# Attention scores of all five blocks by transposed rows and two TensorE products a graph

**Profiler page.** One profiled execution on the slowest core, in us unless ns is written; L12 is line 12 of the kernel. 1 busy time (PEld: TensorE's weight loads), 2 busy tenths in 40 slices (PEclk: granted clock), 3 DMA queues, 4 the chain that ended last, 5 costly groups with the idle time before them and its releaser, 6 DMA issues.

```text
span 154.4 us, 2929 instructions; the slowest of 8 cores (152.1 to 154.4 us)
## 1 busy us (share of the span) xinstructions
PE 136.2 (88%) x939; PEld 127.6 (83%) x939; DVE 108.5 (70%) x453; ACT 80.0 (52%) x158; POOL 44.6 (29%) x77
## 2 busy tenths in 40 slices
PE   0157839699999999999999999999999999999990
PEld 0046728599999999899879889998899999999990
DVE  0464989993998999996998676799384675243262
ACT  3006446237598746794473574839827332636500
POOL 5220954762222772032635303021232010000000
PEclk9999999999999999999999999999999999999999
DMA  3585991000000010000100000001000000110001
GB/s 82 134 251 141 278 279 31 0 0 4 0 4 4 2 34 0 0 4 0 51 2 4 0 0 0 0 4 54 18 0 0 4 0 0 39 33 0 0 0 51
DMA packets 9294, 5.83 MB, mean 38 GB/s; under 512 B 944, under 2 KB 8768, under 8 KB 9280
## 3 DMA queue, kind: packets, MB, share of 16 engines
q1 hardware_dynamic: 8992, 5.46, 12.6%
q10 hardware_dynamic: 288, 0.20, 0.8%
HBM read 4.60 MB, written 1.05 MB: 37 GB/s over the span
## 4 chain that ended last, share of the span: by engine, by line
PE 60%; DVE 16%; issue 8%; DMA 5%; SPq 5%; POOL 3%; ACT 1%; DVEq 0%; POOLq 0%; ACTq 0%
PE y_bank L736 31%; PE hid_bank L765 8%; PE hid_bank L766 8%; PE hid_bank L771 8%; DMA b_rows<-L_ffn_b_dram 5%; DVE acc L521 2%; PE bank_a L849 2%; DVE score L600 2%; SPq L287 1%; DVE x_norm L527 1%; PE bank_a L775 1%; DVE y_norm L527 1%; SPq L286 1%; DVE st_h L507 1%; POOL xn_lo L406 1%
## 5 line engine op out<-in xcount | busy, mean ns | idle before, releaser
L434 ACT ACTIVATE hid<-hid_bank,b_sb 128x384 f32<-128x384 f32 (+2 forms) x80 | 45.8, 604 | 32.8 <-PE hid_bank L771 32.5
L736 PE MATMUL y_bank<-W_sb,hid 128*128 128x128 f32 x512 | 62.1, 276 | 0.2 <-DVE acc L521 0.2
L736 PEld LDWEIGHTS y_bank<-W_sb,hid 128*128 128x128 f32 x512 | 60.2, 192 | 1.0 <-issue 0.5
L521 DVE SCALAR_TENSOR_TENSOR acc<-y_bank,gate,acc 128x128 f32<-128x128 f32 x128 | 36.6, 344 | 20.1 <-PE y_bank L736 19.8
L765 PE MATMUL hid_bank<-xn_hi,W_lo 128*128 128x384 f32 (+2 forms) x80 | 31.0, 388 | 0.0
L766 PE MATMUL hid_bank<-xn_hi,W_hi 128*128 128x384 f32 (+2 forms) x80 | 28.8, 360 | 0.0
L771 PE MATMUL hid_bank<-xn_lo,W_hi 128*128 128x384 f32 (+2 forms) x80 | 27.8, 358 | 0.0
L771 PEld LDWEIGHTS hid_bank<-xn_lo,W_hi 128*128 128x128 f32 x80 | 15.7, 198 | 1.5
L766 PEld LDWEIGHTS hid_bank<-xn_hi,W_hi 128*128 128x128 f32 x80 | 16.0, 200 | 1.0
L765 PEld LDWEIGHTS hid_bank<-xn_hi,W_lo 128*128 128x128 f32 x80 | 15.9, 199 | 1.0
L406 POOL TENSOR_TENSOR xn_lo<-xn,xn_hi 128x384 fp32r<-128x384 f32 (+2 forms) x5 | 5.3, 1053 | 16.9 <-ACT xn L493 16.9
(11 more groups left out here) (106 smaller groups left out, 177.0 us busy)
## 6 DMA issues: line engine op xcount, KB each, us to landing
W_sb<-L_ffn_W_dram SPq DMA_DIRECT2D x1, 1024.0 KB, 11.6
x_in<-x_dram SPq DMA_DIRECT2D x2, 256.0 KB, 7.2
adj_in<-adj_dram SPq DMA_DIRECT2D x2, 256.0 KB, 5.5
out_dram<-acc SPq DMA_DIRECT2D x2, 256.0 KB, 2.3
x_in<-x_dram SPq DMA_DIRECT2D x2, 192.0 KB, 5.9
adj_in<-adj_dram SPq DMA_DIRECT2D x2, 192.0 KB, 6.1
out_dram<-acc SPq DMA_DIRECT2D x2, 192.0 KB, 2.1
x_in<-x_dram SPq DMA_DIRECT2D x1, 128.0 KB, 3.4
```

What stands on the lines that cost most here:

```text
L434: a.activation(hid[e % NH][:, h, 0:tokens], hid_bank[m % NHB][:, 0:tokens], ACT.Gelu, bias=b1_sb[:, m:m + 1]).then_inc(act[m], 1)
L521: ins = v.scalar_tensor_tensor(acc[q][:, j, :], y_bank[e % NYB][:, j * D:(j + 1) * D], gate[q][:, j, e:e + 1], acc[q][:, j, :], ALU.mult, ...
L736: ins = t.matmul(y_bank[e % NYB][:, j * D:(j + 1) * D], hid[e % NH][:, h, cols], W2_sb[:, e * HH + h, :], start=(h == 0), stop=(h == HH - 1))
```

**Old kernel.**

| what | before |
|---|---|
| median time | 159.64 us |
| time of the profiled core's span | 154.4 us (8 cores: 152.1 to 154.4) |
| TensorE busy | 136.2 us, 88% |
| VectorE busy | 108.5 us, 70% |
| ScalarE busy | 80.0 us, 52% |
| GpSimd busy | 44.6 us, 29% |
| chain that ended last | PE 60%, DVE 16%, issue 8% |
| 45 to 60 us: PE, DVE, POOL busy | 15.00 us (115 records), 14.27 us, 6.96 us |
| y_norm, 30 to 125 us (14 of 16) | mean 0.34 us |
| 75 to 90 us: PE, DVE, POOL busy | 14.89 us (94 records), 12.51 us, 6.68 us |

**Computes.**

```python
h = _layernorm(x)
Wh = h @ W                                   # one graph: 128 x 128
s1, s2 = Wh @ a[:F, 0], Wh @ a[F:, 0]
e = s1[:, :, None] + s2[:, None, :]
e = where(e > 0, e, 0.2 * e)
e = where(adj > 0, e, -9e15)
x = x + gelu(layernorm(softmax(e) @ Wh) * gamma + beta)
xn = layernorm(layernorm(x)) * gamma2 + beta2
logits = xn @ Wr + br                        # top 2 of 8, softmax of the two: w_full
for e in range(8):
    y += (gelu(xn @ W1[e] + b1[e]) @ W2[e] + b2[e]) * w_full[..., e]
x = x + y
```

**Modification.** The path that blocks 0 and 1 used now serves all five blocks. GpSimd's products with W a, VectorE's reductions and the tiles `Wa`, `x_Wa` and `s12` are gone, with the TensorE transposes and the ScalarE copy that made `Wa`. The transposed rows `x_normT` become a pair of buffers, and `node_scores.2`, `.3` and `.4` get places in the orders of TensorE and ScalarE.

```diff
@@ -28,7 +28,7 @@
 
 BLOCKS = (2, 3, 4, 4, 3)
 
-EARLY_BLOCKS = 2
+LOADED_FIRST = 2
 EXPERTS = 8
 
 
@@ -44,12 +44,12 @@
 PROGRAM = {
     "PE": """
         node_scores.0 scores.0 node_scores.1 warm.0 probT.0 scores.1 mix.0 project.0 probT.1 mix.1 turn_rows.0
-        warm.0 warm.0 project.1 ffn_norm.0 warm.0 warm.0 logits.0 up.0.0 up.0.1 up.0.2 scores.2 up.0.3 down.0.0
+        warm.0 warm.0 project.1 ffn_norm.0 warm.0 warm.0 logits.0 up.0.0 up.0.1 node_scores.2 up.0.2 up.0.3 scores.2 down.0.0
         gatesT.0 up.0.4 bias_term.0 down.0.1 up.0.5 down.0.2 up.0.6 ffn_norm.1 down.0.3 up.0.7 logits.1 down.0.4
         up.1.0 down.0.5 probT.2 down.0.6 down.0.7 mix.2 up.1.1 project.2 up.1.2 up.1.3 gatesT.1 down.1.0 bias_term.1
-        down.1.1 scores.3 up.1.4 up.1.5 down.1.2 up.1.6 up.1.7 down.1.3 down.1.4 down.1.5 probT.3 down.1.6
+        node_scores.3 down.1.1 up.1.4 scores.3 up.1.5 down.1.2 up.1.6 up.1.7 down.1.3 down.1.4 down.1.5 probT.3 down.1.6
         ffn_norm.2 down.1.7 mix.3 logits.2 up.2.0 project.3 up.2.1 up.2.2 gatesT.2 down.2.0 down.2.1 bias_term.2
-        up.2.3 up.2.4 down.2.2 up.2.5 up.2.6 ffn_norm.3 down.2.3 down.2.4 scores.4 up.2.7 logits.3 down.2.5 down.2.6
+        up.2.3 up.2.4 down.2.2 up.2.5 node_scores.4 up.2.6 ffn_norm.3 down.2.3 scores.4 down.2.4 up.2.7 logits.3 down.2.5 down.2.6
         probT.4 up.3.0 mix.4 down.2.7 gatesT.3 project.4 up.3.1 up.3.2 up.3.3 bias_term.3 down.3.0 down.3.1 up.3.4
         up.3.5 ffn_norm.4 down.3.2 logits.4 down.3.3 up.3.6 down.3.4 up.3.7 down.3.5 down.3.6 up.4.0 down.3.7
         gatesT.4 up.4.1 up.4.2 up.4.3 bias_term.4 down.4.0 down.4.1 down.4.2 up.4.4 up.4.5 up.4.6 down.4.3 up.4.7
@@ -57,28 +57,29 @@
     """,
     "ACT": """
         node_scores.0 softmax.0 node_scores.1 split_W1_hi.0 split_W1_hi.1 split_W1_hi.2 split_W1_hi.3 probT.0 mix.0
-        softmax.1 probT.1 affine.0 turn_rows.0 mix.1 ffn_norm.0 up.0.0 up.0.1 up.0.2 affine.1 up.0.3 gatesT.0 up.0.4
-        up.0.5 up.0.6 ffn_norm.1 up.0.7 softmax.2 probT.2 up.1.0 mix.2 up.1.1 up.1.2 gatesT.1 up.1.3 up.1.4 affine.2
+        softmax.1 probT.1 affine.0 turn_rows.0 mix.1 ffn_norm.0 up.0.0 node_scores.2 up.0.1 up.0.2 affine.1 up.0.3 gatesT.0 up.0.4
+        up.0.5 up.0.6 ffn_norm.1 up.0.7 softmax.2 probT.2 up.1.0 mix.2 up.1.1 up.1.2 gatesT.1 up.1.3 node_scores.3 up.1.4 affine.2
         up.1.5 up.1.6 softmax.3 up.1.7 probT.3 ffn_norm.2 mix.3 up.2.0 up.2.1 up.2.2 gatesT.2 affine.3 up.2.3 up.2.4
-        up.2.5 ffn_norm.3 up.2.6 up.2.7 softmax.4 probT.4 mix.4 up.3.0 up.3.1 gatesT.3 up.3.2 up.3.3 affine.4 up.3.4
+        up.2.5 node_scores.4 ffn_norm.3 up.2.6 up.2.7 softmax.4 probT.4 mix.4 up.3.0 up.3.1 gatesT.3 up.3.2 up.3.3 affine.4 up.3.4
         ffn_norm.4 up.3.5 up.3.6 up.3.7 up.4.0 gatesT.4 up.4.1 up.4.2 up.4.3 up.4.4 up.4.5 up.4.6 up.4.7
     """,
     "DVE": """
         norm_stats.0 normalise.0 W_a.0 norm_stats.1 mask.0 scores.0 normalise.1 mask.1 probT.0 split_W1_lo.0
-        split_b2.0 scores.1 project.0 affine.0 norm_stats.2 probT.1 mask.2 ffn_stats.0 normalise.2 ffn_norm.0
-        project.1 node_scores.2 logits.0 affine.1 gates.0 ffn_stats.1 bias_term.0 down.0.0 down.0.1 ffn_norm.1
+        split_b2.0 scores.1 project.0 affine.0 norm_stats.2 probT.1 mask.2 ffn_stats.0 normalise.2
+        ffn_norm.0
+        project.1 logits.0 affine.1 gates.0 ffn_stats.1 bias_term.0 down.0.0 down.0.1 ffn_norm.1
         scores.2 down.0.2 norm_stats.3 down.0.3 norm_stats.4 down.0.4 down.0.5 logits.1 probT.2 gates.1 down.0.6
-        normalise.3 down.0.7 project.2 node_scores.3 bias_term.1 mask.3 affine.2 down.1.0 scores.3 down.1.1 down.1.2
+        normalise.3 down.0.7 project.2 bias_term.1 mask.3 affine.2 down.1.0 scores.3 down.1.1 down.1.2
         ffn_stats.2 down.1.3 down.1.4 ffn_norm.2 down.1.5 down.1.6 down.1.7 normalise.4 logits.2 gates.2 probT.3
-        project.3 affine.3 bias_term.2 down.2.0 down.2.1 ffn_stats.3 ffn_norm.3 node_scores.4 down.2.2 down.2.3
+        project.3 affine.3 bias_term.2 down.2.0 down.2.1 ffn_stats.3 ffn_norm.3 down.2.2 down.2.3
         mask.4 scores.4 down.2.4 down.2.5 logits.3 gates.3 down.2.6 down.2.7 probT.4 project.4 affine.4 ffn_stats.4
         bias_term.3 down.3.0 ffn_norm.4 down.3.1 down.3.2 down.3.3 logits.4 gates.4 down.3.4 down.3.5 down.3.6
         down.3.7 bias_term.4 down.4.0 down.4.1 down.4.2 down.4.3 down.4.4 down.4.5 down.4.6 down.4.7
     """,
     "POOL": """
         norm_stats.0 norm_stats.1 split_W1_lo.1 split_W1_lo.2 split_W1_lo.3 project.0 split_b2.0 norm_stats.2
-        ffn_stats.0 normalise.2 ffn_norm.0 project.1 logits.0 affine.1 ffn_stats.1 ffn_norm.1 logits.1 norm_stats.3
-        norm_stats.4 normalise.3 project.2 affine.2 ffn_stats.2 ffn_norm.2 logits.2 normalise.4 project.3 affine.3
+        ffn_stats.0 ffn_norm.0 project.1 logits.0 affine.1 ffn_stats.1 ffn_norm.1 logits.1 norm_stats.3
+        norm_stats.4 project.2 affine.2 ffn_stats.2 ffn_norm.2 logits.2 project.3 affine.3
         ffn_stats.3 ffn_norm.3 logits.3 project.4 affine.4 ffn_stats.4 ffn_norm.4 logits.4
     """,
 }
@@ -164,9 +164,7 @@
         mv_a = pair("mv_a", [128, G, 2])
         rstd_a = pair("rstd_a", [128, G])
         x_norm = pair("x_norm", [128, G, D])
-        x_Wa = pair("x_Wa", [128, 2, G, D])
-        s12 = pair("s12", [128, 2, G])
-        x_normT = [sb(f"x_normT{b}", [128, BLOCKS[b], N]) for b in range(EARLY_BLOCKS)]
+        x_normT = pair("x_normT", [128, G, N])
         score = pair("score", [128, G, N])
         mask = pair("mask", [128, G, N])
         neg_max = pair("neg_max", [128, G])
@@ -362,17 +360,6 @@
                     g.tensor_scalar(rstd_a[q][:, 0:n], mv_a[q][:, 0:n, 1], EPS, 1.0,
                                     ALU.add, ALU.mult).then_inc(a_eps, 1)
                     inverse_root(rstd_a[q], n, a_rstd, a_eps, b + 1)
-                if stage == "normalise":
-                    if b == EARLY_BLOCKS:
-
-                        pool.wait_ge(Wa_copied, 1)
-
-                    pool.wait_ge(a_norm, b + 1)
-                    need(pool, a_s12, b - 1 - EARLY_BLOCKS)
-                    for r in range(2):
-                        ins = g.tensor_tensor(x_Wa[q][:, r, 0:n, :], x_norm[q][:, 0:n, :],
-                                              Wa[:, r:r + 1, :].to_broadcast([128, n, D]), ALU.mult)
-                    ins.then_inc(a_prod, 1)
                 if stage == "project":
 
 
@@ -444,8 +431,6 @@
                     a.copy(W1_hi[:, part, :], W1_sb[:, part, :]).then_inc(W1_hi_ready, 1)
                 if stage == "turn_rows":
 
-                    scalar.wait_ge(Wa_done, 1)
-                    a.copy(Wa[:, :, :], hid_bank[1][:, 0:2 * D].rearrange("p (r d) -> p r d", r=2)).then_inc(Wa_copied, 1)
                     scalar.wait_ge(b1_turned, 1)
                     a.copy(b1_sb[:, :], hid_bank[0][:, 0:uses]).then_inc(b1_copied, 1)
                 if stage not in STAGES:
@@ -454,7 +439,8 @@
                 if stage == "node_scores":
 
                     scalar.wait_ge(a_xT, b + 1)
-                    a.copy(x_normT[b][:, :, :], graphs(score_bank[b], b)).then_inc(a_xT_sb, 1)
+                    need(scalar, a_score, b - 1)
+                    a.copy(x_normT[q][:, 0:n, :], graphs(score_bank[b], b)).then_inc(a_xT_sb, 1)
                 if stage == "softmax":
 
                     scalar.wait_ge(a_max, b + 1)
@@ -572,28 +558,13 @@
 
                     dve.wait_ge(a_rstd, b + 1)
                     need(dve, a_mix, b - 1)
-                    need(dve, a_prod, b - 1 - EARLY_BLOCKS)
                     normalise(x_norm[q], in_sbuf(x_in[b], n), mv_a[q], rstd_a[q], a_norm)
-                if stage == "node_scores":
-
-                    dve.wait_ge(a_prod, b + 1 - EARLY_BLOCKS)
-                    need(dve, a_masked, b - 1)
-                    need(dve, a_score, b - 1)
-                    v.tensor_reduce(s12[q][:, :, 0:n], x_Wa[q][:, :, 0:n, :], AX_X, ALU.add).then_inc(a_s12, 1)
                 if stage == "scores":
 
                     dve.wait_ge(a_score, b + 1)
                     dve.wait_ge(a_mask, b + 1)
-                    if b < EARLY_BLOCKS:
-
-                        v.tensor_tensor(mask[q][:, 0:n, :], score_bank[b][:, 0:n * N].rearrange("p (g n) -> p g n", g=n),
-                                        mask[q][:, 0:n, :], ALU.add).then_inc(a_masked, 1)
-                    else:
-                        dve.wait_ge(a_s12, b + 1 - EARLY_BLOCKS)
-                        for j, s2 in enumerate(in_bank(score_bank[b], n)):
-                            ins = v.scalar_tensor_tensor(mask[q][:, j, :], s2, s12[q][:, 0, j:j + 1],
-                                                         mask[q][:, j, :], ALU.add, ALU.add)
-                        ins.then_inc(a_masked, 1)
+                    v.tensor_tensor(mask[q][:, 0:n, :], score_bank[b][:, 0:n * N].rearrange("p (g n) -> p g n", g=n),
+                                    mask[q][:, 0:n, :], ALU.add).then_inc(a_masked, 1)
 
                     dve.wait_ge(a_masked, b + 1)
```

(29 more changed lines are left out.)

**Outcome.** New time over old: 1.0328, so slower.

The changed kernel takes 162.93 us (median of four, 162.52 to 163.92), the kernel before 159.28 us beside it (158.40 to 159.89), which is +3.65 us. The ratio is 1.0328, 95% interval 1.0247 to 1.0409: slower.

A forecast was written before the change was run, and what follows sets the result against it. TensorE was taken to bound the kernel from about 35 us once the expert products begin; +5.0 + 0.3 - 0.9 - 1.6 = +2.8 us, less 0.5, gave +2.3 us: 161.9 us, range 159.6 to 164.2.

The forecast's parts named there:

- 5.0 foreseen: TensorE's queue in blocks 2, 3 and 4: 44 added records of the new score products lengthen the run by 5.0 us.
- 2.1 us for gates and VectorE: Gates of block 2 and other VectorE work: relief expected to shorten the run, 1.6 us plus an estimated 0.5.
- -1.6 us: Gates of block 2: without GpSimd's product beside top_den and its neighbours, TensorE waits less, saving 1.6 us.
- less an estimated 0.5 for other VectorE relief: VectorE's work outside y_norm and block 2's gates: freeing it shortens the run by an estimated 0.5 us.
- -0.9 us: Before the experts: two y_norm operations fall from 1.56 to 0.7 us without GpSimd's multiply, so experts start 0.9 us earlier.
- +0.3 us: Blocks 2 to 4: three new ScalarE copies, one between two Gelus while TensorE waits, add an estimated 0.3 us.

**Why the prediction was wrong.**

The main cause of the slowdown is what the prediction said it was, TensorE's queue: 44 records more, 0.111 us each, 4.9 us against 5.0 foreseen. With blocks 3 and 4 alone on the new path the kernel took 160.59 us against 158.14, and the experts of blocks 1 and 2, among which their scores run, took 2.2 us longer on every core, from 28 records. With one product a graph in place of two they gave 1.5 to 1.6 us back for 14 records. The direction was forecast; the size was too small, +2.3 us (1.4%) against a ratio of 1.0328, 1.0247 to 1.0409, which on 159.64 us would be 164.9 us and past the upper end of 164.2. The medians differ by less, +3.65 us. Measured again, the change came out at 1.0202 (1.0130 to 1.0274) and +3.56 us.

What failed is the relief that the prediction took off the products, 2.1 us for gates and VectorE, of which 0.9 us came; and, at the start of the experts, a ScalarE copy priced at a third of its wait and a clock that was put at nothing.

The steps:

- "-1.6 us" for the gates of block 2, which TensorE was said to wait for. This term failed most, and its own reading came to 1.4 us, while the prediction opened by calling TensorE's waits tenths of a microsecond. VectorE's top_den did fall from 0.97 to 0.17 us when GpSimd no longer multiplied beside it. But the reading that TensorE stood still from 75 to 90 us, as only 94 records ran there against 115 from 45 to 60 us, was false. The four-graph blocks have expert products of 512 columns, start to start 0.23 us, where the three-graph block has 0.17 us, so the stretch held fewer records mostly because they were longer. TensorE waited 0.27 us for those gates: the start after them came 0.50 us behind the one before in the kernel before, and 0.23 us in the changed one. A count compares two stretches only where the mix of records is the same. The Trainium skill, page Perfetto Trace Analysis, section Per-instruction lifecycle, says that TensorE's end times are estimated and not observed; the trace agrees, PE read 14.89 of 15 us busy with that wait inside, so a wait is found by the spacing of starts.
- "less an estimated 0.5 for other VectorE relief". All waits that went among the experts of blocks 1 and 2, the gates included, came to 0.9 us (3.1 us of products, 2.2 us longer), where 2.1 us were counted with the gates. Two are seen one by one, 0.27 us at the gates and 0.33 us at a y_bank product; the other 0.3 us is the difference only.
- "-0.9 us" for y_norm, the two operations before the experts, held: they took 0.60 us in place of 1.56, and with block 2 alone on the new path the experts began 1.0 us earlier, counted from the first use of the b2 rows. With only blocks 3 and 4 on the new path, where GpSimd still multiplies for block 2, they took 1.55 us on every core. The Trainium skill, page GPSIMD Engine Reference, section Key points, says that GpSimd shares its SBUF interfaces with VectorE and that they contend for some of VectorE's instructions; the trace agrees, with 1.56 us beside GpSimd's product and 0.60 us without it.
- "+0.3 us" for ScalarE's three copies was too small. At the copy of block 2 alone TensorE waited 1.0 us, for the copy and the Gelu behind it. In the kernel with two transposes added before the experts (next point), the copy one expert later took the stretch from the first expert product to the first y_bank product from 6.5 to 5.8 us on cores at full clock.
- The clock was not foreseen. Taking away the two transposes of `Wa_cols` removed work of TensorE that stood 6 to 7 us before the experts. From the first expert product to the first y_bank product the changed kernel then took 7.5 to 9.6 us on six cores, whose mean granted clock there was 0.55 to 0.78, and 6.5 us on the two at 1.00; measured again, 7.5 to 9.7 us on all eight. With two transposes put back, six of eight cores took 6.5 us at 1.00. So of the 2.9 us by which this stretch grew on the typical core (4.9 to 7.8), 1.3 us went with the transposes put back. The kernel before ran the stretch at 0.62 to 0.68 on seven cores, so the changed kernel did not have the lower clock of the two; it had more work and longer waits to pay at it. In the time of the slowest core the effect is not shown: +3.76 us on the kernel before with the transposes, +3.65 and +3.56 without.

The sum with measured terms, by the typical core of the profiled execution: -1.0 (y_norm), +2.9 (from the first expert product to the first y_bank product), +2.0 (from there to the end: +2.2 among the experts of blocks 1 and 2, and 0.2 back elsewhere) is +3.9 us. Counted from the first use of the b2 rows, a late input of the experts, to the end, the median core took 137.7 us before and 141.5 after, +3.8. The two cores of the changed kernel that had the full clock throughout that stretch took 140.4 us, +2.7, near the +2.3 forecast; that nearness is luck, as there the missing relief of about 1 us and the copy's wait were set off by a clock higher than the kernel before had.

Stays open: what the slowest core, which is the metric, owes to the change. In the profile it was core 5, whose b2 rows were used only at 19.4 us against 14.8 us at the median; the executions of other variants have such cores too, at 16.7 to 20.3 us, and what sets the landing was not tried. Block 2 alone cost about 0.5 us in two executions and blocks 3 and 4 alone 2.45 us; the two together cost 3.65 and 3.56 us. The missing 0.6 to 0.7 us may be the clock or chance: the first stretch took 6.5 us on all cores with block 2 alone, where the transposes of `Wa_cols` stayed, and 7.8 and 8.0 us on the typical core of the changed kernel. Other places for the added stages in the two orders were tried for one copy only.

**What to carry to other kernels.**

Work moved from engines with slack to the one that is always busy is paid record by record; price it by start-to-start spacing, and credit relief elsewhere only with gaps that the busy engine's starts show. Compare counts of records only between stretches with the same shapes. When a transfer between engines is added in an in-order queue, look at what stands behind it: here a 0.6 us copy before a Gelu cost 1.0 us of TensorE. Before comparing a stretch in two kernels, read the granted clock of both in it.

**What the runs showed of the hardware.**

Two transposes 5 to 6 us before the experts went with a higher granted clock in the changed kernel. Of its core executions 69% had a mean granted clock of 0.972 or more with them and 25% without (four executions of eight cores with them, nine without). It takes more than the transposes: the kernel before and the one with blocks 3 and 4 alone have two such transposes too, 6 to 8 us before the experts, and none of their 96 and 32 core executions timed beside the experiments reached 0.972 (the one core of the kernel before that showed 1.00, in its own profile, had the record spacing of half clock), while 15 of 16 did with block 2 alone, where y_norm was short and the transposes came 5 to 6 us before. The Trainium skill, page TensorE: Matmul & The Clock Gate, section Part 4: PE-mode transpose, says of a transpose that "it doesn't count as PE-busy the same way"; these runs go the other way, though whether the transposes' work or the moment at which it came did it was not tried.

Expert records of 256 columns followed each other at 0.21 us while the clock was at half (1.2 GHz) and at 0.12 us at the full one (2.4 GHz). The two y_norm operations of VectorE took 1.55 to 1.56 us on every core of the two kernels in which GpSimd multiplied beside them, and 0.60 us on every core of the other six.
